# Skip sums behind the gate and up blocks of two groups, and one gated product ahead of the moments

## Chip, core and metric

The kernel runs on one core of a Trainium2 chip. The metric is the time of one execution on the device in microseconds; shown are the median of three runs and one execution that was profiled.

## What is computed

Two residual layers over x of shape 8 x 256 x 512 (batch, row, length), cut to what matters here:

```python
# layer 1: causal convolution of products of rows, eight rows (heads) at a time
kv  = v[:, :, :, None, :] * ctx[:, :, None, :, :]        # v = layernorm(x)
y   = irfft(rfft(kv, 2L) * rfft(k, 2L))[..., :L]         # one filter k per head row
y   = y + kv * skip                                      # skip path
x   = x + einsum('bhijl,bhil->bhjl', y, ctx)
# layer 2: shared expert plus the best two of eight experts
xf  = layernorm(x)
shared = (silu(xf @ wg.T) * (xf @ wu.T)) @ wd.T          # inner width 704
routed = sum over the top 2 of 2.5 * weight * expert(xf) # inner width 352 each
x   = x + shared + routed
```

## The kernel before

The 256 rows of each batch element are cut into four groups g = 0 to 3 of 64 rows, and each group into eight convolution stages h, so that there are 32 stages s = 8 g + h. A stage is 30 matmuls of 128 x 512 (`convolve`): every product is split into a high and a low half-precision part and summed from three matmuls. The stages of the rows overlap with the second layer of the group before: while the convolutions of group g run, TensorE also runs the six gate and up blocks (`gate_up(g - 1, m)`, m = 0 to 5; block 0 has 12 matmuls, the others 24) and later the down products (`down`).

Five engines work from five lists that are written out by hand; semaphores are the only order between them.

- TensorE (`pe`): in group g, after stages h = 6 and 7, it runs two skip sums of the group after (`skip_sum(g + 1, q)`, a matmul of fp32 with a block matrix that adds up eight heads), and then `gate_up(g - 1, h - 2)`, that is blocks 4 and 5. A skip sum waits for `skip_ready`, a gate and up block for `hm_done` of the block before it. The third and fourth value transposes of the next group (`prepare(g + 1, ...)`) come ahead of block 3, and wait through `take` until ACT has copied the first two out of their banks (`turned`).
- DVE (`dve`): multiplies the convolution by the context (`products`), adds up the heads (`total`), takes low parts (`low_parts`), and in between makes the skip product (`skip_product`), the skip term that uses the sum (`skip_term`), the gated product (`gated`: a product, then, after ACT's cast, the low part), the choice of experts (`pick`, `pairs`) and the moments of the next group's rows (`value_moments`, followed by `values`, which needs POOL's inverse root).
- ACT (`act`): silu (`gated_silu`), cast of the high part (`gated_high`), filters (`turn_filter`), high parts of the products of rows (`high_parts`).
- POOL (`pool`): products of rows (`outer(s + 2)`), low parts of some stages, the inverse root (`inverse_root`), and the scatter of rows to the experts (`send_rows`).
- SP (`sp`): issues the loads and stores, in one list.

The skip product has no buffer of its own: it is written into `hm` (even q) and `silu` (odd q), `skipped = [hm, silu]`, the same buffers that the gated block uses. In the list before, TensorE reads them in the skip sums ahead of the block whose silu overwrites them, so the block's own semaphore is enough.

After the four groups come the shared expert of the last group, the loading and splitting of the expert weights, and 39 tiles of the routed experts, each of which ends in a scatter add to the output by an indirect DMA.

Of the kernel before, what the change touches and what calls it, by code (L numbers as in the profile page):

```python
# [19 lines left out]
G = H // HG  # L20
RG = HG * NH
TG = B * RG
Q = TG // P
# [6 lines left out]
SM = -(-SFF // P)  # L30
# [28 lines left out]
def xattn_moe(nc, x, ctx, ctx_hidden, skip, krev, gate_w, shared_w, expert_w, consts, table0, zeros, out):  # L59
# [9 lines left out]
    with ExitStack() as stack:  # L69
# [3 lines left out]
        def sem(name):  # L73
            return stack.enter_context(nc.semaphore(name))
# [187 lines left out]
        skipsum_ready = sem("skipsum_ready")  # L262
# [154 lines left out]
        def half_tile(m):  # L417

            return isinstance(m, int) and m == 0
# [388 lines left out]
        def _(pe):  # L808
# [46 lines left out]
            def skip_sum(g, q):  # L855

                t = take()
                pe.wait_ge(skip_ready, Q * g + q + 1)
                nc.tensor.matmul(t, block8, skipped[q % 2][:], start=True, stop=True).then_inc(skipsum_ready, 1)
# [114 lines left out]
            for g in range(1, G):  # L974
                s0 = g * HG
                convolve(s0)
                mix_out(g - 1, range(0, 2))
                if g > 1:
                    if g == 2:
                        pe.wait_ge(shared_l, SH_PIECES)  # L980
                    down(g - 2, 0)
                mix_out(g - 1, range(2, Q))
                if g > 1:
                    for q in range(1, Q):
                        down(g - 2, q)
                convolve(s0 + 1)
                convolve(s0 + 2)
                if g == 1:
                    convolve(s0 + 3, range(0, LB - 1))
                logits(g - 1)  # L990
                gate_up(g - 1, 0)
                convolve(s0 + 3, range(LB - 1, LB) if g == 1 else range(LB))
                gate_up(g - 1, 1)
                if g == 1:
                    skip_sum(1, 0)
                    skip_sum(1, 1)
                if g == G - 1:
                    ranks(g - 1)
                convolve(s0 + 4)
                gate_up(g - 1, 2)  # L1000
                if g == 1:
                    skip_sum(1, 2)
                    skip_sum(1, 3)
                if 1 < g < G - 1:
                    prepare(g + 1, range(0, 2))
                convolve(s0 + 5)
                if g < G - 1:
                    prepare(g + 1, range(2 if g > 1 else 0, Q if g > 1 else 2))
                gate_up(g - 1, 3)
                if g == 1:  # L1010
                    prepare(g + 1, range(2, Q))
                if g < G - 1:
                    ranks(g - 1)
                for h in range(6, HG):
                    convolve(s0 + h)
                    if g < G - 1:
                        skip_sum(g + 1, 2 * h - 2 * HG + 4)
                        skip_sum(g + 1, 2 * h - 2 * HG + 5)
                        gate_up(g - 1, h - 2)
            gate_up(G - 2, SM - 2)  # L1020
            mix_out(G - 1)
            gate_up(G - 2, SM - 1)
# [93 lines left out]
        def _(act):  # L1116
# [86 lines left out]
            def gated_silu(g, m, gate=GATE):  # L1203
                act.wait_ge(gu_ready, SM * g + m + 1)
                p = slice(0, HALF if half_tile(m) else P)
                if g == 0 and m in (1, 2):
                    act.wait_ge(skipsum_ready, Q + 2 * m)
                nc.scalar.activation(silu[p, :], gate[p, :], ACT.Silu, scale=1 / WS).then_inc(silu_ready, 1)

            def gated_high(g, m):  # L1210
# [206 lines left out]
        def _(dve):  # L1417
# [65 lines left out]
            def finish(s, h, g):  # L1483

                products(s, h, g)
                total(s, h)
# [32 lines left out]
            def value_moments(g):  # L1519

                dve.wait_ge(x_in[g], 32)
                moments(x_tok[g % 3])
# [124 lines left out]
            def gated(g, m, up=UP):  # L1647
                gated_product(g, m, up)
                gated_low(g, m)
# [109 lines left out]
            for g in range(1, G):  # L1759
                s0 = g * HG  # L1760
                if g == 1:
                    products(s0, 0, g, range(0, LB - 1))
                    low_parts(s0 + 1)
                    products(s0, 0, g, range(LB - 1, LB))
                    mixed_tile(0, 0)
                    mixed_tile(0, 1)
                    mixed_tile(0, 2)
                    dve.wait_ge(outT_ready, Q * g)
                    total(s0, 0)
                    mixed_tile(0, 3)  # L1770
                    mixed_moments(0)
                    mixed_moments(0, True)
                    products(s0 + 1, 1, g, range(0, 1))
                elif g == 2:
                    low_parts(s0 + 1)
                    products(s0, 0, g)
                    mixed(g - 1)
                    add_shared(g - 2, 0)
                    total(s0, 0)
                    add_shared(g - 2, 1)  # L1780
                else:
                    low_parts(s0 + 1)
                    products(s0, 0, g)
                    mixed_tile(g - 1, 0)
                    mixed_tile(g - 1, 1)
                    mixed_moments(g - 1)
                    mixed_tile(g - 1, 2)
                    dve.wait_ge(outT_ready, Q * g)
                    total(s0, 0)
                    add_shared(g - 2, 0)  # L1790
                    mixed_tile(g - 1, 3)
                    add_shared(g - 2, 1)
                    mixed_moments(g - 1, True)
                mixed_shift(g - 1)
                low_parts(s0 + 2)
                if g > 1:
                    feed_low(g - 1)
                    add_shared(g - 2, 2)
                    add_shared(g - 2, 3)
                if g == 1:  # L1800
                    products(s0 + 1, 1, g, range(1, LB))
                    feed_low(0, range(0, 1))
                    total(s0 + 1, 1)
                    feed_low(0, range(1, 3))
                    products(s0 + 2, 2, g, range(0, 1))
                    low_parts(s0 + 3)
                    feed_low(0, range(3, Q))
                    products(s0 + 2, 2, g, range(1, LB))
                    total(s0 + 2, 2)
                else:  # L1810
                    finish(s0 + 1, 1, g)
                    low_parts(s0 + 3)
                    finish(s0 + 2, 2, g)
                low_parts(s0 + 4)
                if g == 1:
                    products(s0 + 3, 3, g, range(0, LB - 1))
                gated(g - 1, 0)
                if g == 1:
                    products(s0 + 3, 3, g, range(LB - 1, LB))
                    total(s0 + 3, 3)  # L1820
                    skip_product(1, 0)
                    skip_product(1, 1)
                    skip_term(1, 0)
                    skip_term(1, 1)
                    gated(0, 1)
                    skip_product(1, 2)
                    skip_product(1, 3)
                    pick(0)
                    value_moments(2)
                elif g == 2:  # L1830
                    finish(s0 + 3, 3, g)
                    pick(g - 1)
                    value_moments(g + 1)
                    values(g + 1)
                    gated(g - 1, 1)
                else:
                    pick(g - 1)
                    finish(s0 + 3, 3, g)
                    gated(g - 1, 1)
                for h in range(4, HG):  # L1840
                    low_parts(s0 + h + 1)
                    if h == (6 if g < G - 1 else 4):
                        pairs(g - 1)
                    finish(s0 + h, h, g)
                    if g == 1 and h == 4:
                        values(2)
                        skip_term(1, 2)
                        skip_term(1, 3)
                    if g == G - 1 and h == HG - 1:
                        expert(0, 0)  # L1850
                    if g < G - 1 and h >= HG - 2:
                        skip_term(g + 1, 2 * h - 2 * HG + 4)
                        skip_term(g + 1, 2 * h - 2 * HG + 5)
                    if g < G - 1 or h < HG - 2:
                        gated(g - 1, h - 2)
                    if g < G - 1 and HG - 3 <= h < HG - 1:
                        skip_product(g + 1, 2 * h - 2 * HG + 6)
                        skip_product(g + 1, 2 * h - 2 * HG + 7)
# [156 lines left out]
```

## Time and profile before

| | us |
|---|---|
| median of three runs | 700.07 |
| lowest and highest | 695.95, 702.88 |
| profiled execution, its time | 701.15 |
| its span, first to last instruction | 699.4 |
| TensorE busy | 650.1 |
| DVE busy | 449.6 |
| POOL busy | 350.7 |
| ACT busy | 292.3 |

Times in the rows are microseconds from the start of the span. In a timeline row the first number is the start, the second the duration, and what stands in brackets is how long the engine was idle before and what released it. A matmul is shown with its latency, so consecutive matmuls overlap in the rows.

### The profile page before, as it was taken

To read this page: it belongs to the slowest core of one execution; us is meant where nothing else is said; L and a number is where in the kernel's file an instruction comes from. 1 tells how busy PE (TensorE), PEld (TensorE's weight loads), DVE (VectorE), ACT (ScalarE), POOL (GpSimd) and SP (SyncE) were. 2 spreads that over 40 slices of the span, in tenths; PEclk is the share of its full clock that TensorE was granted. 3 is DMA by queue.
4 is the path that set the end of the run, shared out by engine and by line. 5 is a ranking of instruction groups with operands and counts; after the bars stand their busy time and mean duration, and the time that the engine had idled before them with its cause. 6 is when DMAs were issued, how large, how long until landed. Compare 5 with 4: busy or idle time off the path is not lost.

```text
span 699.4 us, 11546 instructions
## 1 busy us (share of the span) xinstructions
PE 650.1 (93%) x3475; PEld 328.7 (47%) x3476; DVE 449.6 (64%) x725; ACT 292.3 (42%) x372; POOL 350.7 (50%) x290
## 2 busy tenths in 40 slices
PE   5879878989999989999999999998979999999994
PEld 3534433434444444444444444455535555555552
DVE  4999999889987678987887778865421111222110
ACT  4347569434135444234631286534423232233221
POOL 2999899965757257676564006301232233222223
PEclk9999999999999999999999999999989999999997
DMA  6944335203327600414214659959997888888864
GB/s 194 289 130 106 96 99 120 48 24 82 137 76 148 140 15 16 137 32 85 69 29 158 267 141 327 359 130 244 226 123 124 124 136 130 132 127 134 130 90 61
DMA packets 130519, 91.57 MB, mean 131 GB/s; under 512 B 96992, under 2 KB 110816, under 8 KB 129952
## 3 DMA queue, kind: packets, MB, share of 16 engines
q1 hardware_dynamic: 121728, 71.49, 41.6%
q0 software_dynamic: 8176, 18.75, 15.4%
q10 hardware_dynamic: 576, 0.82, 0.5%
q8 instruction: 23, 0.38, 0.2%
q14 instruction: 16, 0.13, 0.1%
HBM read 46.32 MB, written 25.65 MB: 103 GB/s over the span
## 4 chain that ended last, share of the span: by engine, by line
PE 49%; DVE 22%; DMA 8%; issue 6%; ACT 5%; POOL 5%; SPq 3%; POOLq 0%; DVEq 0%; ACTq 0%
PE banks L823 14%; PE banks L824 14%; PE banks L825 14%; DVE arena L1494 3%; DVE mixT L1501 3%; POOL arena L665 3%; DMA out<-xf,ids 3%; DVE arena L1708 2%; DVE stats L1507 2%; PE banks L915 2%; DMA mixT<-x_tok 1%; DVE silu L1536 1%; PE banks L919 1%; PE banks L920 1%; DMA arena<-split_filters 1%
## 5 line engine op out<-in xcount | busy, mean ns | idle before, releaser
L665 POOL TENSOR_TENSOR arena<-arena 128x512 f32<-128x512 f32 x120 | 141.8, 1214 | 42.4 <-DVE arena L1480 22.6
L785 POOL DMA_INDIRECT out<-xf,ids x39 | 62.7, 1607 | 179.6 <-DMA out<-xf,ids 102.1
L823 PE MATMUL banks<-arena 128*128 128x512 f16 (+1 forms) x330 | 123.7, 375 | 15.5 <-DVE arena L1494 6.5
L824 PE MATMUL banks<-arena 128*128 128x512 f16 (+1 forms) x330 | 123.5, 374 | 0.0
L825 PE MATMUL banks<-arena 128*128 128x512 f16 (+1 forms) x330 | 123.4, 374 | 0.0
L823 PE MATMUL banks<-arena,normed 128*128 x312 | 97.7, 313 | 0.0
L824 PE MATMUL banks<-arena,normed 128*128 x312 | 97.7, 313 | 0.0
L825 PE MATMUL banks<-arena,normed 128*128 x312 | 97.7, 313 | 0.0
L1910 DVE SCALAR_TENSOR_TENSOR hm<-banks,silu 128x256 f32<-128x256 f32 x39 | 16.5, 424 | 120.2 <-PE banks L825 119.7
L1494 DVE TENSOR_TENSOR arena<-banks,arena 128x512 f32<-128x512 f32 x128 | 80.4, 680 | 9.8 <-PE banks L825 9.5
L1128 ACT ACTIVATE arena<-arena 128x2048 f16<-128x2048 f32 x31 | 59.1, 1905 | 54.4 <-POOL arena L665 51.6
L1501 DVE TENSOR_REDUCE mixT<-arena 128x256 f32<-128x2048 f32 x32 | 73.1, 2284 | 1.0
L693 POOL TENSOR_TENSOR arena<-arena 128x512 f16<-128x512 f32 x56 | 66.3, 1215 | 6.5 <-ACT arena L1128 6.5
L823 PE MATMUL banks<-xf,arena 128*128 128x512 f16 x176 | 66.7, 379 | 2.9 <-DVE hm L1658 2.9
L825 PE MATMUL banks<-xf,arena 128*128 128x512 f16 x176 | 66.7, 379 | 0.0
L824 PE MATMUL banks<-xf,arena 128*128 128x512 f16 x176 | 66.7, 379 | 0.0
L823 PEld LDWEIGHTS banks<-arena 128*128 128x128 f16 x330 | 32.3, 98 | 56.9 <-issue 14.6
L1121 ACT ACTIVATE arena<-arena 128x1024 f16<-128x1024 f16 x31 | 32.6, 1052 | 46.1 <-PE banks L825 29.9
L1386 ACT CAST x_tok<-hm 128x384 f16<-128x384 f32 x37 | 18.9, 511 | 78.4 <-DVE hm L1912 69.8
L823 PE MATMUL banks<-arena,mixT 128*128 x117 | 45.1, 385 | 6.6 <-DMA mixT<-x_tok 6.2
L825 PEld LDWEIGHTS banks<-arena 128*128 128x128 f16 x330 | 32.4, 98 | 37.3 <-issue 0.8
L824 PEld LDWEIGHTS banks<-arena 128*128 128x128 f16 x330 | 32.4, 98 | 35.3 <-issue 1.2
(196 smaller groups left out, 1073.3 us busy)
## 6 DMA issues: line engine op xcount, KB each, us to landing
arena<-split_filters SPq DMA_DIRECT2D x31, 256.0 KB, 3.5
arena<-in_expert_w SPq DMA_DIRECT2D x12, 544.0 KB, 8.1
stages<-in_expert_w SPq DMA_DIRECT2D x10, 544.0 KB, 4.9
arena<-in_ctx_hidden SPq DMA_DIRECT2D x4, 1024.0 KB, 7.9
arena<-in_ctx SPq DMA_DIRECT2D x8, 512.0 KB, 6.4
out<-x_tok SPq DMA_DIRECT2D x6, 512.0 KB, 5.6
x_tok<-in_expert_w SPq DMA_DIRECT2D x5, 544.0 KB
mixT<-in_expert_w SPq DMA_DIRECT2D x5, 544.0 KB, 7.7
```

The costliest lines, as they stand in the source:

```text
L665: nc.gpsimd.tensor_tensor(kv[s % 2][:, lb * COLS:(lb + 1) * COLS].rearrange("p (b j i) -> p b j i", i=NH, j=NH), v[:, a, None, :].to_broad ...
L693: nc.gpsimd.tensor_tensor(kvl[s % SPLITS][:, c], kv[s % 2][:, c], kvh[s % SPLITS][:, c], ALU.subtract).then_inc(kvl_by_pool, 1)
L785: nc.gpsimd.indirect_dma_start(out=out, out_offset=bass.IndirectOffsetOnAxis(ap=ids[slot][:, 0:1], axis=0), in_=yg[slot], in_offset=None, ...
L823: nc.tensor.matmul(dst, wh, xh, start=(k == 0), stop=False)
L824: nc.tensor.matmul(dst, wh, xl, start=False, stop=False)
L825: last = nc.tensor.matmul(dst, wl, xh, start=False, stop=(k == n - 1))
L1121: nc.scalar.activation(filt[s % 2].rearrange("p (t l) -> p t l", t=2), backward(filt_raw, 2), ACT.Copy).then_inc(filt_ready, 1)
L1128: nc.scalar.activation(kvh[s % SPLITS], kv[s % 2], ACT.Copy).then_inc(kvh_ready, 1)
L1386: nc.scalar.copy(by_token[slot][:, 0:FK * P], hm[:, 0:FK * P]).then_inc(r_hh, 1)
L1494: nc.vector.tensor_tensor(prod[:, n * COLS:(n + 1) * COLS].rearrange("p (b j i) -> p b j i", i=NH, j=NH), bank[n].rearrange("p (b j i) -> ...
L1501: nc.vector.tensor_reduce(heads(mixT)[:, :, h * NH:(h + 1) * NH], prod.rearrange("p (a j i) -> p a j i", i=NH, j=NH), AX_X, ALU.add).then_ ...
L1910: nc.vector.scalar_tensor_tensor(out=hm[:, 0:whole], in0=up[:, 0:whole], scalar=1 / WS, in1=silu[:, 0:whole], op0=ALU.mult, op1=ALU.mult)
```

## The change

The two skip sums after stages 6 and 7 of groups 1 and 2 now stand behind the gate and up block. Since they are then read later than that block, the silu of blocks 4 and 5 of groups 0 and 1 waits on ACT until the sums have read the two buffers. On DVE, in group 2, the gated product of block 1 of group 1 moves in front of the moments of group 3.

```diff
                 for h in range(6, HG):
                     convolve(s0 + h)
                     if g < G - 1:
+                        gate_up(g - 1, h - 2)
                         skip_sum(g + 1, 2 * h - 2 * HG + 4)
                         skip_sum(g + 1, 2 * h - 2 * HG + 5)
-                        gate_up(g - 1, h - 2)
...
                 if g == 0 and m in (1, 2):
                     act.wait_ge(skipsum_ready, Q + 2 * m)
+                elif g < G - 2 and m >= SM - 2:
+                    act.wait_ge(skipsum_ready, Q * (g + 2) + 2 * (m - SM + 3))
                 nc.scalar.activation(silu[p, :], gate[p, :], ACT.Silu, scale=1 / WS).then_inc(silu_ready, 1)
...
                 elif g == 2:
                     finish(s0 + 3, 3, g)
                     pick(g - 1)
+                    gated(g - 1, 1)
                     value_moments(g + 1)
                     values(g + 1)
-                    gated(g - 1, 1)
```

## Rows read from the trace of the kernel before

**Rows 1.** Page, part 1: busy time, share of the span, instructions
```profile
PE 650.1 (93%) x3475; PEld 328.7 (47%) x3476; DVE 449.6 (64%) x725; ACT 292.3 (42%) x372; POOL 350.7 (50%) x290
```

**Rows 2.** Busy time by stretch: stretch, its length, engines, TensorE clock, DMA share, GB/s
```profile
252.00:312.00 60.00, 57.59 (x277) 27.69 (x278) 50.75 (x69) 24.54 (x27) 44.88 (x41) 1.00 0.19 58
480.00:700.00 220.00, 202.92 (x1191) 117.00 (x1188) 47.74 (x113) 65.43 (x114) 62.67 (x39) 0.97 0.84 133
```

**Rows 3.** Timeline of TensorE, around its three waits
```profile
183.06 0.38 PE L825 MATMUL banks<-arena 128*128 128x512 f16 x1
185.09 1.10 PE L859 MATMUL banks<-hm,con 128*128 128x512 f32 x2 [1.64 <-DVE hm L1536]
186.02 1.02 PE L859 MATMUL banks<-silu,con 128*128 128x512 f32 x2
186.88 0.38 PE L823 MATMUL banks<-xf,arena 128*128 128x512 f16 x1
...
250.50 0.38 PE L825 MATMUL banks<-arena 128*128 128x512 f16 x1
252.92 0.39 PE L823 MATMUL banks<-xf,arena 128*128 128x512 f16 x1 [2.04 <-DVE hm L1658]
...
291.27 0.38 PE L825 MATMUL banks<-arena 128*128 128x512 f16 x1
293.14 1.10 PE L859 MATMUL banks<-hm,con 128*128 128x512 f32 x2 [1.49 <-DVE hm L1536]
```

**Rows 4.** Timeline of DVE, 179 to 204 us
```profile
179.38 0.69 DVE L1543 TENSOR_TENSOR banks<-banks,arena 128x512 f32<-128x512 f32 x1
...
182.04 0.68 DVE L1658 SCALAR_TENSOR_TENSOR hm<-banks,silu 128x512 f32<-128x512 f32 x1
...
184.86 0.75 DVE L1536 SCALAR_TENSOR_TENSOR silu<-arena,skip_col,normed 128x512 f32<-128x512 f32 x1
...
192.43 0.69 DVE L1543 TENSOR_TENSOR banks<-banks,arena 128x512 f32<-128x512 f32 x1
...
203.99 1.29 DVE L1679 SCALAR_TENSOR_TENSOR x_tok<-banks,x_tok 128x512 f32<-128x512 f32 x2 [1.28 <-PE banks L845]
```

**Rows 5.** Timelines of DVE and TensorE where TensorE follows closely
```profile
207.13 0.68 DVE L1672 SCALAR_TENSOR_TENSOR x_tok<-banks,x_tok 128x512 f32<-128x512 f32 x1
208.04 0.38 PE L915 MATMUL banks<-arena,hTh 128*128 128x512 f16 x1
...
238.30 0.69 DVE L1658 SCALAR_TENSOR_TENSOR hm<-banks,silu 64x512 f32<-64x512 f32 x1 [4.15 <-ACT silu L1208]
239.05 0.39 PE L823 MATMUL banks<-xf,arena 128*128 128x512 f16 x1
```

**Rows 6.** Timelines of DVE, POOL, ACT and TensorE around the moments of group 3
```profile
246.96 2.46 DVE L1507 BATCH_NORM_STATS2 stats<-x_tok 128x6 f32<-128x512 f32 x4
...
251.09 4.95 POOL L693 TENSOR_TENSOR arena<-arena 128x512 f16<-128x512 f32 x4
253.55 1.47 DVE L1666 TENSOR_TENSOR hTl<-hm,hTh 128x512 f16<-128x512 f32 x1 [0.69 <-ACT hTh L1217]
256.12 4.14 POOL L665 TENSOR_TENSOR arena<-arena 128x512 f32<-128x512 f32 x4
262.62 1.06 ACT L1168 COPY arena<-banks 128x512 f32<-128x512 f32 x2
262.75 0.69 DVE L1666 TENSOR_TENSOR hTl<-hm,hTh 128x512 f16<-128x512 f32 x1 [2.41 <-ACT hTh L1217]
265.46 1.04 PE L845 MATMUL banks<-con,normed 128*128 128x128 f32 x8
272.34 0.69 DVE L1658 SCALAR_TENSOR_TENSOR hm<-banks,silu 128x512 f32<-128x512 f32 x1 [1.99 <-ACT silu L1208]
...
300.80 4.51 POOL L693 TENSOR_TENSOR arena<-arena 128x512 f16<-128x512 f32 x4
```

**Rows 7.** Timeline of DVE at the start of the fourth group
```profile
303.31 0.69 DVE L1658 SCALAR_TENSOR_TENSOR hm<-banks,silu 128x512 f32<-128x512 f32 x1
312.05 0.69 DVE L1679 SCALAR_TENSOR_TENSOR arena<-banks,arena 128x512 f32<-128x512 f32 x1 [1.27 <-PE banks L845]
```

**Rows 8.** Chain that ended last; timeline of TensorE; DMA issues (KB, us to landing)
```profile
509.75 10.47 DMA mixT<-x_tok
520.35 0.61 PE L823 MATMUL banks<-arena,mixT 128*128 x1 [4.39 <-DMA mixT<-x_tok]
...
mixT<-x_tok SPq DMA_TRANSPOSE x37, 3.0
```

## The prediction

> **What bounds the kernel now.** I read the page's engine shares first: TensorE is busy for 93% of the span, DVE for 64% [rows 1]. A mean hides stages, so next the busy times by stretch: from 252 to 312 us TensorE is busy for 57.6 of 60 us and DVE for 50.8, at a granted clock of 1.00 (its upper level, 2.4 GHz); after 480 us TensorE has 203 of 220 and DVE 48 [rows 2]. So the stage that the change touches is TensorE's, with DVE close behind, and what can be won there is TensorE's idle time. The timeline of TensorE finds it: besides gaps under 0.5 us, three waits stand between 170 and 390 us [rows 3]. Matmuls follow each other every 0.22 us though each is shown with 0.38, so the true gap is from start plus 0.22 to the next start: 185.09 - 183.28 = 1.81 us (skip sum of group 3 behind the skip product), 252.92 - 250.72 = 2.20 us (block 2 of gate and up behind a gated product), 293.14 - 291.49 = 1.65 us (the skip sum again, a group later). Together 5.66 us, 0.8% of the time: the ceiling of what the change aims at.
>
> Below, s is the convolution stage, (g, m) block m of gate and up of group g, and a shift is the new time less the old one.
>
> **First swap, stages 14 and 15.** No instruction is added or removed; two skip sums (185.09 to 186.88, 1.79 us for both [rows 3]) change places with a block of 24 matmuls (24 x 0.216 = 5.18 us). After stage 15, TensorE now meets block (0,5) first. That waits for the product of block (0,4), which ended at 182.04 + 0.68 = 182.72 [rows 4]; TensorE is free at 183.28, so the wait is gone with 0.56 us to spare. Block (0,5) runs to 188.5 and the two sums to 190.25; their skip products were done by 185.6. Stage 16 starts 1.81 us earlier.
>
> Does something get late? The skip terms on DVE wait for the sums, which now end 5.2 us later in the first pair (176.8) and about 3.4 us later in the second (190.25). DVE asks at 179.38 and 192.43 [rows 4], so 2.6 and 2.2 us remain. The added wait on ACT holds the silu until the sums are read, which is when the old order released it anyway; behind it on ACT stand the cast of the high part and the next filter and high parts, none of which comes later than before. I cost it at nothing; without that cover it would be one sum, 0.9 us, per block.
>
> DVE gains nothing at 192 us, as it works without a gap there. It gains at 203.99, where it waited 1.28 us for transposes [rows 4] that stand behind stage 16 on TensorE: shift -1.28. Then TensorE falls back on DVE twice. The third down product started at 208.04, only 0.23 after the addition that it needs (207.13 + 0.68 = 207.81); DVE's -1.28 puts that at 206.53, TensorE's at 206.23, so 0.3 is lost. And block (1,1) started at 239.05, just behind the product of (1,0) (238.30 + 0.69 = 238.99) [rows 5]. That one waits for a silu behind a filter load; the load is issued behind stores that wait for DVE. All that moves by 1.28. From here TensorE's shift is -1.28.
>
> **Third part, the product of (1,1) ahead of the moments.** The choice of the new groups' experts ends when the moments start, 246.96 [rows 6]; the silu is long there. With the shift the product runs at 245.7 to 246.4, and TensorE comes for it at 249.44: the 2.20 us are gone, shift -3.48. But the moments now start behind product, cast and low part: 3 x 0.69 = 2.07 us later, +0.79 in all. On them hangs, through the inverse root, POOL's queue: low parts of stage 21 (251.09), outer product 23 (256.12); then ACT's high parts 23, its cast for (1,2), and the copies of the turned values (262.62) [rows 6]. All come 0.79 later: the first copy ends at 263.95. The second pair of value transposes on TensorE needs that bank. It ran at 265.46 [rows 6]; TensorE would now be there at 261.98 and has to wait until 263.95. So of 2.20 us some 2 are lost again, and the shift behind it is about -1.45. DVE waits longer for the same cast (2.41 us before, some 4.5 now), but had 2.0 us of idle time at the next silu, so it comes back to about -1.28.
>
> What POOL's low parts will take is not certain: four took 4.95 us here, with a DVE low part at 1.47 us beside them, and 4.51 us elsewhere [rows 6]. I keep 4.95, the rows of this place; 4.51 would give 0.4 back. The Trainium skill (SBUF — State Buffer, section Who interferes with whom) says that a DVE instruction with two SBUF inputs and a GpSimd instruction that reads SBUF exclude each other. By that rule the moved low part no longer meets POOL's batch, and the sum would be 3.5 us in place of the 3.05 below.
>
> **Second swap, stages 22 and 23.** The same as the first. The margins are the same to 0.1 us, and the gap of 1.65 us is gone: shift -3.1 at stage 24. DVE stays at -1.28: its next product (303.31) waits for a silu that ACT takes behind high parts, which wait for POOL. At 312.05 its wait of 1.27 us for transposes goes [rows 7]: -2.55. TensorE once more meets the addition 0.1 us early: -3.05. No wait of TensorE over 0.7 us follows until 480 us, and the expert loads start behind the last sum of stage 31, so they move along.
>
> **Sum.** -1.28 (first swap), -0.17 (third part), -1.6 (second swap): -3.05 us. The profiled execution has a span of 699.4 and a time of 701.15; that becomes 698.1. The median of the three runs is 700.07, 1.1 below the profiled one, so I predict 697.0.
>
> **Rivals.**
> - A, as above: -2.3 to -3.5, chance 0.50.
> - B, the wait only moves: TensorE no longer waits for the skip product but for the gated product in front of it. For: the product had only 0.56 us to spare, and third part and first swap both end in a later wait. Against: DVE's work ahead of it is unchanged. If the product comes 1.8 us later, each swap gives nothing; then 0 to -2, 698 to 700. Chance 0.20.
> - C, more comes back: POOL's batch at 4.51, or the value transposes find their bank earlier. -3.5 to the ceiling of 5.66: 694.4 to 696.5. Chance 0.12.
> - D, slower: a collision at the start of the expert tiles. There TensorE waited 4.39 us for a transfer of hidden values that took 10.47 us where the median is 3.0 [rows 8], while DMA is 84% busy [rows 2]. DVE and TensorE arrive with shifts 0.5 us apart, so the queues meet otherwise; one more such transfer is 7.5 us late. It decides as soon as it is later than the tile's work that TensorE has in hand plus the 3.05 won. 7.5 - 3.05 = +4.4: 704.5. Nothing in the rows says that it comes. Chance 0.10.
> - E, the reverse: the 4.39 us wait goes with the rest: -7.4, 692.6. Chance 0.08.
>
> **How the numbers follow.** The three runs before lie 7 us apart (695.95 to 702.88), so their median carries some 2 us of its own either way. A alone, with that, is 694.5 to 699.8; B and C add a little on both sides, D above 701 and E below 693 are left out. Range 693.0 to 701.0. One per cent is 7 us, about what a measurement here can tell from no change. Faster by more needs E: 0.07. Slower by more needs D with a slow median: 0.03. Within: 0.90.
>
> **What would show it.** No wait in front of the skip sums after stages 15 and 23 and none in front of block (1,2); a new wait of about 2 us of TensorE in front of the second pair of value transposes of group 3; DVE without idle time before its third mixed tile in both groups; DVE's low part of (1,2) waiting 4 to 5 us; the moments before POOL's root 0.8 us later. Wrong would be: a wait for the gated product in front of blocks (0,5) or (1,5), DVE waiting for a skip sum, or a time that differs in the tiles behind 480 us.

## The result, and the profile after

The changed kernel takes 695.18 us (median of 14 runs, 692.59 to 697.41) against 699.01 us for the kernel before in the same rounds (14 runs, 695.95 to 702.88): a ratio of 0.9956, with a 95% interval of 0.9936 to 0.9975. By the ratio that is 3.1 us less (1.7 to 4.5 by the interval; the two medians lie 3.8 us apart), within one per cent, and inside the range. The forecast was 697.0 us, 3.05 less. As a time it was 1.8 us too high, of which 1.1 is the median before, which is that much lower in these rounds than the one from which the forecast was worked out.

The engine shares hardly move, as a saving of 0.4% would have it; TensorE has the same work as in [rows 1] in a span of 692.1 us. Page of the changed kernel, part 1:

```profile
PE 650.0 (94%) x3475; PEld 328.0 (47%) x3476; DVE 450.4 (65%) x725; ACT 292.2 (42%) x372; POOL 347.4 (50%) x290
```

The three waits that carried the sum are looked for in TensorE's timeline of the changed kernel, which answers to [rows 3]; a row without a bracket is one that waited for nothing worth showing. The prediction counts a gap from 0.22 us after the start of the matmul before, which gives 0.15 to 0.17 us more than the bracket; where its numbers are answered, the gap counted its way is given too.

```profile
183.56 0.38 PE L825 MATMUL banks<-arena 128*128 128x512 f16 x1
183.78 0.38 PE L823 MATMUL banks<-xf,arena 128*128 128x512 f16 x1
188.96 1.02 PE L859 MATMUL banks<-hm,con 128*128 128x512 f32 x2
190.67 0.38 PE L823 MATMUL banks<-arena 128*128 128x512 f16 x1
...
207.25 0.39 PE L915 MATMUL banks<-arena,hTh 128*128 128x512 f16 x1 [0.44 <-DVE x_tok L1674]
...
238.63 0.39 PE L823 MATMUL banks<-xf,arena 128*128 128x512 f16 x1 [0.22 <-DVE hm L1660]
...
250.29 0.38 PE L823 MATMUL banks<-xf,arena 128*128 128x512 f16 x1
...
262.61 0.38 PE L825 MATMUL banks<-arena 128*128 128x512 f16 x1
264.38 1.14 PE L845 MATMUL banks<-con,normed 128*128 128x128 f32 x8 [1.40 <-ACT arena L1168]
...
290.51 0.38 PE L823 MATMUL banks<-xf,arena 128*128 128x512 f16 x1
295.69 1.02 PE L859 MATMUL banks<-hm,con 128*128 128x512 f32 x2
...
313.20 0.38 PE L920 MATMUL banks<-arena,hTh 128*128 128x512 f16 x1
313.88 0.39 PE L915 MATMUL banks<-arena,hTh 128*128 128x512 f16 x1 [0.31 <-DVE x_tok L1674]
```

Block (0,5) follows stage 15 without a gap (183.56, 183.78), the two sums behind it follow the block, and blocks (1,2) at 250.29 and (1,5) at 290.51 wait for nothing either. The new wait stands in front of the value transposes at 264.38, but with 1.40 us (264.38 - 262.83 = 1.55 counted the prediction's way, where it had 263.95 - 261.98 = 1.97).

On DVE (rows of before in [rows 4], [rows 5] and [rows 6]), timeline of the changed kernel:

```profile
182.66 0.68 DVE L1660 SCALAR_TENSOR_TENSOR hm<-banks,silu 128x512 f32<-128x512 f32 x1
193.06 0.69 DVE L1545 TENSOR_TENSOR banks<-banks,arena 128x512 f32<-128x512 f32 x1
203.38 1.29 DVE L1681 SCALAR_TENSOR_TENSOR x_tok<-banks,x_tok 128x512 f32<-128x512 f32 x2
237.88 0.69 DVE L1660 SCALAR_TENSOR_TENSOR hm<-banks,silu 64x512 f32<-64x512 f32 x1 [4.50 <-ACT silu L1210]
246.54 0.68 DVE L1660 SCALAR_TENSOR_TENSOR hm<-banks,silu 128x512 f32<-128x512 f32 x1
248.52 2.47 DVE L1509 BATCH_NORM_STATS2 stats<-x_tok 128x6 f32<-128x512 f32 x4
263.88 0.69 DVE L1668 TENSOR_TENSOR hTl<-hm,hTh 128x512 f16<-128x512 f32 x1 [4.73 <-ACT hTh L1219]
289.61 0.68 DVE L1660 SCALAR_TENSOR_TENSOR hm<-banks,silu 128x512 f32<-128x512 f32 x1
310.34 0.69 DVE L1681 SCALAR_TENSOR_TENSOR arena<-banks,arena 128x512 f32<-128x512 f32 x1
```

The idle 1.28 us at the mixed tile (203.38) is gone, and so is the 1.27 us a group later (310.34). The skip term at 193.06 waits for nothing, and the wait for the cast at 263.88 grew from 2.41 to 4.73 us. Counted from stage 14, the moments start 0.95 us later than before (248.52 - 163.93 = 84.59 against 246.96 - 163.32 = 83.64); about 0.8 was predicted.

**Where the time went.** The profiled execution took 693.85 us, 7.3 less than the one of before, but only part of that is the change's. I cut each span at two marks of the trace, the first matmul of stage 14 and the start of the last pair of output transposes of the fourth group (TensorE's timeline, of before and then of after):

```profile
163.32 0.38 PE L823 MATMUL banks<-arena 128*128 128x512 f16 x1
...
395.20 1.25 PE L845 MATMUL banks<-con,mixT 128*128 128x128 f32 x8 [0.35 <-DVE x_tok L1679]
```

```profile
163.93 0.38 PE L823 MATMUL banks<-arena 128*128 128x512 f16 x1
...
393.00 1.25 PE L845 MATMUL banks<-con,mixT 128*128 128x128 f32 x8 [0.35 <-DVE x_tok L1681]
```

The stretch between them is cut once more at DVE's product of block (1,0), its only 64x512 product there: A is from stage 14 to that product (before: 238.30 - 163.32 = 74.98; after: 237.88 - 163.93 = 73.95), B from there to the end of the stretch. Of the 7.3 us, 2.8 lie in the stretch and 5.1 behind it, in the expert tiles; ahead of stage 14 the changed kernel took 0.6 more. The runs below show that the part behind it lasts between 298 and 304 us by execution; the one of before that was shown had the longest.

| us | stretch | A | B | behind |
|---|---|---|---|---|
| before | 231.88 | 74.98 | 156.90 | 304.2 |
| after | 229.07 | 73.95 | 155.12 | 299.1 |
| after less before | -2.81 | -1.03 | -1.78 | -5.1 |

### The profile page after: what moved, and what is told of

It is laid out like the page before. It is cut to its first block, busy times and chain, and to the rows that moved or that the text cites. A ratio compares the mean times of both kernels' runs of the same rounds, so it can differ in the third digit from the quotient of the medians.

```text
span 692.1 us, 11550 instructions
## 1 busy us (share of the span) xinstructions
PE 650.0 (94%) x3475; PEld 328.0 (47%) x3476; DVE 450.4 (65%) x725; ACT 292.2 (42%) x372; POOL 347.4 (50%) x290
## 4 chain that ended last, share of the span: by engine, by line
PE 44%; DVE 23%; issue 8%; POOL 8%; DMA 7%; ACT 5%; SPq 4%; POOLq 1%; DVEq 0%; ACTq 0%
PE banks L823 13%; PE banks L824 13%; PE banks L825 13%; POOL arena L665 4%; DVE arena L1496 4%; DMA out<-xf,ids 3%; DVE mixT L1503 3%; DVE stats L1509 2%; DVE arena L1710 2%; PE banks L915 2%; POOL arena L693 1%; ACT hTh L1219 1%; POOL pair_rows L716 1%; DVE silu L1538 1%; DVE arena L1482 1%
## 5 line engine op out<-in xcount | busy, mean ns | idle before, releaser
L665 POOL TENSOR_TENSOR arena<-arena 128x512 f32<-128x512 f32 x120 | 139.4, 1193 | 42.8 <-DVE arena L1482 30.0
```

What stands on the lines that cost most here:

```text
L665: nc.gpsimd.tensor_tensor(kv[s % 2][:, lb * COLS:(lb + 1) * COLS].rearrange("p (b j i) -> p b j i", i=NH, j=NH), v[:, a, None, :].to_broad ...
```

## Experiments

My theory: each swap takes away one wait of TensorE (the first shortens stretch A by 1.28 us, the second stretch B by 1.6), and the moved product takes one away that comes back at the value transposes, so that it is worth nothing. The rivals: the moved product carries part of the gain; the gain is one of the expert tiles; the gated product only just comes in time; POOL's shorter batch decides. Runs e1 to e4 shared one set of runs of before, as did e5 to e8 and e9 to e12.

**e1 and e2: the two halves of the change.** e1 is the changed kernel with

```diff
-                    gated(g - 1, 1)
                     value_moments(g + 1)
                     values(g + 1)
+                    gated(g - 1, 1)
```

and e2 is the kernel before with only that move made.

> Both swaps of skip sums and block, the gated product left behind the moments as before. Measured by the stretch of TensorE from the first matmul of stage 14 to the second pair of the last output transposes: 231.9 us in the kernel before, 229.1 with the whole change. Theory (the swaps carry nearly all, the third part gives back what it wins): the wait of 2.0 us in front of block (1,2) is there again, no wait in front of the second pair of value transposes, stretch 229.1 to 229.4, time 2.5 to 3 us under before. Rival (the third part is worth its whole wait of 2.2 us): stretch 231 or more, time under 1 us from before.

> The gated product of block 1 ahead of the moments alone, skip sums as before. Theory: block (1,2) starts without a wait, 2.2 us earlier; the moments start 1.6 to 2.1 us later, and TensorE meets them at the second pair of value transposes with a new wait of 1.3 to 2 us; stretch 231.2 to 231.9 (0 to 0.7 us shorter), time not distinguishable from before. Rival (whole gain): stretch 229.7, time 2.2 us under before. Rival (slower by the late moments): stretch over 232.5.

e1: 694.18 us, ratio 0.9962 (0.9939 to 0.9986). e2: 698.07 us, ratio 1.0009 (0.9987 to 1.003). The swaps carry the change; for the move alone no gain shows. TensorE's timeline of e1 has the wait in front of block (1,2) again, with its old size:

```profile
252.50 0.39 PE L823 MATMUL banks<-xf,arena 128*128 128x512 f16 x1 [2.05 <-DVE hm L1660]
```

In e2 it is gone, and the timeline shows where it went, to the transposes and to the skip sum (1.98 where before had 1.49):

```profile
266.35 1.14 PE L845 MATMUL banks<-con,normed 128*128 128x128 f32 x8 [1.39 <-ACT arena L1168]
...
294.62 1.10 PE L859 MATMUL banks<-hm,con 128*128 128x512 f32 x2 [1.98 <-DVE hm L1536]
```

B is 156.83 against 156.90 in e2, and 155.18 in e1 against 155.12 after: the move gains 0.06 to 0.07 us, where 0.17 was predicted.

In the changed kernel the move does bring TensorE forward for a while. Counted from the product of (1,0), the mixed tile's last transposes start at 308.64 - 237.88 = 70.76 us in after and at 309.19 - 237.87 = 71.32 in e1, 0.56 earlier. Then TensorE has to wait for DVE's addition at 313.88 (a gap of 313.88 - 313.42 = 0.46 us), while e1 comes to the same place without a gap and starts only 0.07 us later, counted the same way:

```profile
313.73 0.38 PE L920 MATMUL banks<-arena,hTh 128*128 128x512 f16 x1
313.94 0.38 PE L915 MATMUL banks<-arena,hTh 128*128 128x512 f16 x1
```

DVE starts that addition at 313.14 - 237.88 = 75.26 us in after and at 313.20 - 237.87 = 75.33 in e1, so it sets this point in the changed kernel, and what TensorE won ahead of it is lost.

**e9 and e10: one swap each.** Only for one value of g (1 in e9, 2 in e10) does the block stand ahead of the sums, and ACT's wait with it; the move on DVE is not made. The edit of e9 against the kernel before:

```diff
+                    if g == 1:
+                        gate_up(g - 1, h - 2)
                     if g < G - 1:
                         skip_sum(g + 1, 2 * h - 2 * HG + 4)
                         skip_sum(g + 1, 2 * h - 2 * HG + 5)
+                    if g < G - 1 and g != 1:
                         gate_up(g - 1, h - 2)
...
+                elif g == 0 and m >= SM - 2:
+                    act.wait_ge(skipsum_ready, Q * (g + 2) + 2 * (m - SM + 3))
```

> Only the skip sums of group 2 (behind stages 14 and 15) stand behind their block; those of group 3 and the moments as before. Theory (the first swap wins at most 1.3 us, and gives back what block (1,1) waits for its product behind a filter load, 0.2 to 1.05 us in the profiles so far): no wait in front of the sums after stage 15, 2.0 us in front of block (1,2), 1.5 us in front of the sums after stage 23, stretch 230.6 to 231.7 us. Rival (what TensorE wins here it loses in front of the sums of group 3): that wait 2.2 us or more and the stretch 231.8 or more.

> Only the skip sums of group 3 (behind stages 22 and 23) stand behind their block; the rest as before. Theory (this swap is worth its whole wait of 1.65 us, less 0.1 to 0.3 at the next down product): the waits of 1.6 us after stage 15 and 2.0 us in front of block (1,2) as before, none after stage 23, stretch 230.2 to 230.5 us. Rival (DVE, not the order, held TensorE there): a wait in front of block (1,5), stretch 231.5 or more. In the second profile of the kernel before, block (1,2) ran at a lower granted clock behind its wait and was 1.7 us longer; if that comes here, it is added.

One execution each: e9 699.19 us, e10 694.09 us. Most of the difference between the two is not the swaps': their spans differ by 4.9 us, of which 2.9 lie behind the stretch (301.3 and 298.4 us), 1.5 ahead of stage 14 and 0.5 in the stretch. Within the stretch the two add up:

| us | A | B |
|---|---|---|
| without first swap (before, e4, e10, e2) | 74.98, 74.84, 74.92, 75.21 | |
| with it (after, e5, e12, e1, e9; e3, e6, e8 below) | 73.95, 74.77, 72.97, 74.52, 73.65; 73.32, 73.96, 74.06 | |
| without second swap (before, e9, e2) | | 156.90, 156.91, 156.83 |
| with it (e1, e10) | | 155.18, 155.17 |
| second swap and move (after, e5, e12) | | 155.12, 155.12, 155.07 |

The second swap is worth 1.73 us (156.90 - 155.17) and the same to 0.01 us wherever it is made. The first is worth 0.2 to 2.0, by execution. The B of e4, 158.61, is left out of the table; what is in it stands below. TensorE's timeline of e10 keeps the wait of the swap that isn't made, and the one in front of block (1,2):

```profile
185.59 1.10 PE L859 MATMUL banks<-hm,con 128*128 128x512 f32 x2 [1.64 <-DVE hm L1541]
...
253.37 0.39 PE L823 MATMUL banks<-xf,arena 128*128 128x512 f16 x1 [2.03 <-DVE hm L1663]
```

**e4, e5 and e12: before and after once more, unchanged.** They ask what one execution says.

> The kernel before once more, unchanged. The profiled execution with the change was 7.3 us shorter than the one before it, of which 2.8 us lie in the stretch of stages 14 to 31 and some 5 us behind it, among the expert tiles, where a wait of TensorE of 4.4 us for a transfer of hidden values is not seen any more. Theory (that part differs from execution to execution): the second profile of the same kernel has another wait there, the part behind the last output transposes 300 to 306 us long. Rival (the change did it): again 304.2 within 0.5 us, with a wait of 4 us or more.

> The changed kernel once more, unchanged, on the same chip and in the same rounds as the split product below. Expected 0.4 to 0.5% under the kernel before; stretch of stages 14 to 31 again 229.1 us, with the wait of 1.4 us in front of the second pair of value transposes. A stretch or a wait that differs by over 0.5 us would show how far one profile can be trusted.

> The changed kernel once more, beside the runs above and in the same rounds. Expected 0.4 to 0.6% under the kernel before, stretch 229.1 to 229.9 us (229.07 and 229.89 so far), the difference again that of the wait in front of block (1,1).

e5: 693.5 us, ratio 0.9934 (0.9911 to 0.9958). e12: 693.65 us, ratio 0.9944 (0.9914 to 0.9973). e4: 700.22 us in one execution. The stretch of the changed kernel is 229.89 us in e5 and 228.04 in e12, where about 229.1 was expected. TensorE's wait at block (1,1) is 0.22 us in after, 1.05 in e5, and none in e12. Timeline of TensorE in e5, then in e12:

```profile
237.82 0.39 PE L823 MATMUL banks<-xf,arena 128*128 128x512 f16 x1 [1.05 <-DVE hm L1660]
...
263.57 1.14 PE L845 MATMUL banks<-con,normed 128*128 128x128 f32 x8 [1.40 <-ACT arena L1168]
```

```profile
238.57 0.38 PE L823 MATMUL banks<-xf,arena 128*128 128x512 f16 x1
...
263.75 1.14 PE L845 MATMUL banks<-con,normed 128*128 128x128 f32 x8 [0.83 <-ACT arena L1168]
```

What varies is the load of the filter of stage 20. SP issues it, ACT's copy of the filter waits for it, and the silu that the product of (1,0) needs stands on ACT behind that copy. Its row in the chain that ended last (start, duration), in before and then in e5:

```profile
224.85 8.46 DMA arena<-split_filters
```

```profile
222.70 9.38 DMA arena<-split_filters
```

Counted from stage 14, SP issues this load at 61.45 to 61.59 us in the four executions without the first swap, and at 60.10 to 60.53 (mean 60.25) in the eight with it, e3, e6 and e8 below among them (e7 and e11, which change what stands ahead of it, are left out): 61.53 - 60.25 = 1.28 us earlier. From the issue to the copy it then takes 8.41 to 8.65 us without the swap and 7.87 to 9.40 with it. The copy starts 4.97 us before the product of (1,0) in all twelve (4.98 in e8), so what varies in A is when this load is issued and how long it takes.

e4 shows something else: block (1,2), after its wait of 1.97 us, had matmuls 0.43 us apart where the others have 0.22. TensorE's timeline of e4, then busy times of the same stretch of before and of e4 (stretch, its length, engines, granted clock, DMA share, GB/s):

```profile
252.55 0.39 PE L823 MATMUL banks<-xf,arena 128*128 128x512 f16 x1 [1.97 <-DVE hm L1658]
...
253.35 0.63 PE L823 MATMUL banks<-xf,arena 128*128 128x512 f16 x1
```

```profile
252.50:257.90 5.40, 4.98 (x24) 2.27 (x25) 4.68 (x7) 4.40 (x6) 5.32 (x5) 1.00 0.00 0
```

```profile
252.50:257.90 5.40, 5.35 (x17) 2.11 (x18) 4.69 (x6) 4.39 (x6) 5.32 (x6) 0.68 0.00 0
```

The granted clock is 0.68 in place of 1.00: part of the block ran at the lower level, 1.2 GHz, and it took 7.04 us instead of 5.36. So in this execution the place of the wait, which the change takes away, cost 1.7 us more than the wait's length. That happened in one of the five executions that had the wait (before, e4, e1, e9 and e10, with 1.97 to 2.05 us); no run shows whether the wait set it off. Another pause gives a second count: near 96 us TensorE waits 2.34 or 2.35 us for DVE in every one of the fourteen executions, and in five of them (e2, e4, e5, e8, e9) several matmuls right behind it are 0.43 us apart too.

**e7: is the gated product in time?** The low part of the next group's first stage, 2.28 us of DVE, is put ahead of the gated product of block 4; the work is the same, only its order on DVE differs.

```diff
-                    low_parts(s0 + h + 1)
+                    if g == G - 1 or h < HG - 1:
+                        low_parts(s0 + h + 1)
...
+                    if g < G - 1 and h == HG - 2:
+                        low_parts(s0 + HG)
```

> The whole change, but the low part of the first stage of the next group (2.28 us on DVE) stands ahead of the gated product of block 4 in place of behind it, so that this product ends 2.28 us later; DVE does the same work. Theory (the swap pays only as long as the product of block 4 is done when TensorE comes, with 0.5 us to spare): new waits of 1.6 to 1.8 us in front of blocks (0,5) and (1,5), released by the product, and the stretch back at 231.3 to 232.1 us, as if nothing had been swapped. Rival (the spare time is larger, or the wait is hidden elsewhere): waits under 1 us and a stretch under 230.5 us.

One execution, 697.28 us. TensorE now waits for the gated product in both groups; its timeline:

```profile
186.59 0.39 PE L823 MATMUL banks<-xf,arena 128*128 128x512 f16 x1 [1.65 <-DVE hm L1660]
...
294.74 0.39 PE L823 MATMUL banks<-xf,arena 128*128 128x512 f16 x1 [1.87 <-DVE hm L1660]
```

The stretch is 231.80 us, that of before (231.88): a product that is 2.28 us later takes back all that the swaps give. That is rival B as it was priced, and in the changed kernel it doesn't happen: the product of (0,4) is done at 182.66 + 0.68 = 183.34 there, 0.44 us ahead of block (0,5); 0.56 was predicted. A group later less is left: the product of (1,4) is done at 289.61 + 0.68 = 290.29, only 0.22 us ahead of block (1,5), because the move has brought TensorE forward. Without the move (e1) it is 0.69.

**e3, e6 and e8: only the product ahead of the moments.** Block (1,2) needs the product, not the low part. e3 takes the low part behind the moments, e8 behind the values too; e6 is e3 once more.

```diff
-                    gated(g - 1, 1)
+                    gated_product(g - 1, 1)
                     value_moments(g + 1)
+                    gated_low(g - 1, 1)
                     values(g + 1)
```

> The whole change, but only the product of block 1 stands ahead of the moments; its low part stands between the moments and the values, where DVE waited 1.1 us for POOL's inverse root. Theory (the new wait of 1.40 us at the value transposes is the delay of the moments by cast and low part, 1.38 us): moments 0.7 us behind the choice of experts in place of 2.0, wait at the value transposes 0 to 0.3, stretch 1.2 to 1.4 us shorter than with the change (227.7 to 227.9), time 1.3 us under it. Rival (the low part on DVE and the inverse root on POOL get into each other's way): the root takes 0.6 us longer, stretch 0.6 to 0.8 us shorter. Rival (something else then holds TensorE, the gated product of (1,4)): a wait in front of block (1,5), no shorter stretch.

> The split product once more: product of block (1,1) ahead of the moments, its low part behind them. Its stretch was 227.4 us, 1.7 us under that of the change, but its time was no lower than the change's first result within the intervals of 0.2%. Theory (the 1.7 us reach the end): 0.2% under the change run beside it. Rival (they are taken back by the expert tiles, whose transfers set the end): same time as the change, its part behind the last output transposes 1.5 us longer than that of the change in the mean of the profiles.

> The split product with the low part of block (1,1) one place later, behind the values, so that it runs on DVE beside POOL's low parts of stage 21. Theory (a DVE instruction with two inputs in SBUF and a POOL instruction that reads SBUF exclude each other): that low part takes 1.4 to 1.5 us in place of 0.69, POOL's four low parts 4.9 to 5.0 in place of 4.51, and the stretch is 0.3 to 0.8 us longer than with the low part ahead of the values (227.4). Rival (what was long in the kernel before was chance): 0.69 and 4.5 us, stretch 227.4.

e3: 694.11 us, ratio 0.9959 (0.9938 to 0.9981). e6: 692.84 us, 0.9935 (0.9909 to 0.996). e8: 696.47 us in one execution. B is 154.09, 154.07 and 154.27, that is 0.8 to 1.0 us under the change's 155.10, and the stretch 227.41, 228.03 and 228.33. In the time this does not show: e6 has 0.9935 where the change has 0.9934 in the same rounds (e5), and the intervals are 0.5% wide, 3.5 us. The rival, that the expert tiles take it back, is not borne out by the profiles: the part behind lasts 298.7 and 299.0 us in e3 and e6, and 299.1, 300.8 and 298.8 in the change's three. DVE's moments start where its product ends, the transposes wait for nothing in e3 (0.37 us in e6, 0.53 in e8), and POOL's root takes longer beside the low part (1.38 us; 1.01 without it). Timelines of DVE, POOL and TensorE in e3:

```profile
245.53 0.69 DVE L1660 SCALAR_TENSOR_TENSOR hm<-banks,silu 128x512 f32<-128x512 f32 x1
246.13 2.46 DVE L1509 BATCH_NORM_STATS2 stats<-x_tok 128x6 f32<-128x512 f32 x4
249.12 0.68 DVE L1668 TENSOR_TENSOR hTl<-hm,hTh 128x512 f16<-128x512 f32 x1
...
249.29 1.38 POOL L698 TENSOR_TENSOR rstd<-var_eps,minus_half 128x4 f32<-128x4 f32 x1 [12.08 <-DVE var_eps L1515]
...
262.35 1.14 PE L845 MATMUL banks<-con,normed 128*128 128x128 f32 x8
```

**e11: the filter of stage 20 (28 in the last group) asked for first.** e3 with one more edit: SP issues this load ahead of the store and the context load of the next group, where it stood behind them.

```diff
                 if g >= 2:
+                    load_filter(s0 + 4)
                     sp.wait_ge(base_ready, Q * (g - 1))
...
-                load_filter(s0 + 4)
+                if g == 1:
+                    load_filter(s0 + 4)
```

> The split product (e3), and in groups 2 and 3 SP issues the load of the filter of stage 20 (28) ahead of the store of the finished rows and of the context load, not behind them. Theory (block (1,1) waits for the gated product of (1,0), that for a silu which stands on ACT behind the filter of stage 20, whose load takes 8.4 to 9.4 us beside the other transfers): the load takes 3 to 5 us, ACT turns the filter 4 us or more earlier, DVE's idle time of 4.5 us in front of that product goes to under 1, no wait in front of block (1,1); stretch 226.5 to 227.3 us, time 0 to 1 us under the split product. Rival (the rows of group 3, now loaded later, arrive late for the moments): a wait of DVE for x ahead of the moments and a stretch over 228 us.

e11: 690.66 us (689.49 to 692.45), ratio 0.9896 (0.9864 to 0.9928), 3 us under the change in the same rounds (e12, 693.65). The intervals of the two ratios still overlap a little. The load is issued first, ACT's copy no longer waits for it, and DVE's product of (1,0), which waited 4.50 us in after, has no bracket. Timelines of SP, ACT and DVE in e11:

```profile
222.19 0.37 SPq L434 DMA_DIRECT2D arena<-split_filters  x1
223.01 1.33 SPq L450 DMA_DIRECT2D out<-x_tok  x2
...
227.58 1.06 ACT L1123 ACTIVATE arena<-arena 128x1024 f16<-128x1024 f16 x1 [2.10 <-PE banks L827]
...
232.76 0.69 DVE L1662 SCALAR_TENSOR_TENSOR hm<-banks,silu 64x512 f32<-64x512 f32 x1
```

A falls to 69.45, 4.5 us under the 73.95 of after, but the stretch only to 226.47, 0.9 to 1.6 us under e3 and e6: the product is then ready before TensorE asks for it, and TensorE sets the stretch. Against the change's stretches (228.04 to 229.89 in its three executions) it is 1.6 to 3.4 us, which is what the 3 us of the medians would have it.

## Why the prediction was right, and where it was not

**First swap: the steps on TensorE and DVE held.** The wait goes with the product in time, no skip term waits, DVE's idle time at the mixed tile goes, and what hangs on DVE moves by 1.28 us: SP's issue of the filter did so, in the mean of twelve executions. **"All that moves by 1.28" failed in its last link.** It carried the shift from the issue to the product over a load whose duration I took as fixed. The load takes 7.87 to 9.40 us by execution, so the product that block (1,1) needs comes 0.2 to 2.0 us earlier, 1.1 in the mean (74.99 - 73.90 over the four and the eight executions), in place of 1.28. The mean itself can't be told from 1.28 with this scatter; what failed is the fixed duration. The loss at the third down product (at 207.25) was 0.59 us counted the prediction's way (207.25 - 206.66), where it had 0.3; it changed nothing where block (1,1) then waited for the product, as in after and e5.

**Third part: the place of the new wait was right, its size was not.** The term "I keep 4.95" for POOL's batch was mis-sized: it took 4.52. Timeline of POOL in after:

```profile
252.66 4.52 POOL L693 TENSOR_TENSOR arena<-arena 128x512 f16<-128x512 f32 x4
```

The batch is 0.43 us shorter, and the transposes' gap is 1.55 us in place of 1.97, 0.42 less: that one term is the whole miss. The Trainium skill's rule that was weighed there (SBUF — State Buffer, section Who interferes with whom) was nearer than the row I kept: where DVE's low part no longer lies beside the batch (after, e2, e3, e5, e7) it takes 4.51 or 4.52 us, where it does (before, e4, e1) 4.95. What the rule was to add to the sum did not come, though: it gave 3.5 us, and the move alone is worth 0.06 to 0.07 us in B (e2, e1 against after).

**The step behind it failed: "TensorE once more meets the addition 0.1 us early".** With the shorter batch TensorE stood 0.46 us early at 313.88 and lost that to DVE. In e1, without the move, it loses nothing there. That the third part still came out near its 0.17 us is luck: two misses, of 0.43 us on POOL and about 0.4 at the addition, took each other away. The 0.17 was also loosely added, as 2.20 - 1.97 is 0.23.

**Second swap: right in its size,** 1.73 us where 1.6 was predicted. "The margins are the same to 0.1 us" did not hold: 0.44 us are left ahead of block (0,5) and 0.22 ahead of (1,5).

**Sum.** -1.1, -0.07 and -1.73 make -2.9 us; the prediction had -3.05, with misses of either sign in its three terms, and the first rounds measured -3.1 (-4.5 to -1.7). The mean of the three ratios of the change is 0.9945, -3.8 us. Whether the 0.9 us between that and the pieces is more than chance stays open. e4's block at the lower clock is one thing that the sum did not have; how often it comes, five executions can't tell.

**The rivals.** Rival A is what happened. Rival B is a real mechanism, priced rightly (e7), whose condition isn't met. Rival C's premise, the shorter batch, came true without its gain. Rivals D and E both rested on a single row: the wait of 4.39 us at the start of the tiles [rows 8]. It is 2.44 us in e4, the same kernel, and no such wait for a transfer in after is over 0.55 us there, so its size belongs to an execution, not to the kernel. The tile part after was 5.1 us shorter than in the profile of before, as rival E had it, but the change's three comparisons show only 3.1 to 4.6 us for the whole execution.

## What to carry to other kernels

Carry a shift along a dependence chain only as far as its durations repeat; a transfer queued behind others passes on the shift of its issue and adds its own scatter, here ±0.8 us. To read a gain of one or two microseconds from executions that scatter by seven, cut the span at marks that both kernels have, and compare the pieces over several executions: B of the changed kernel repeated to 0.05 us (155.07 to 155.12) where its times lay up to 8 us apart. When a wait is removed and comes back, look for the part of the moved work that the waiting engine doesn't need; and when an engine waits for a small load, look at what was issued ahead of it in its queue.

## What was not expected of the hardware

- A 256 KB load issued behind 512 KB transfers took 7.9 to 9.4 us, where the median of the three filter loads around it is 3.5 to 4.1 (DMA issues from 205 to 245 us, in before, after and e5); issued first (e11), it was not waited for.
- TensorE idled for 1.97 us and then ran part of a block at 1.2 GHz once (e4), and not after the four other pauses, of 2.03 to 2.05 us, at that place. Behind the pause of 2.34 to 2.35 us near 96 us the same happened in five of fourteen executions; the granted clock was 0.69 from 100 to 104 us in e9, and 1.00 in before.
- In e8 DVE's low part lay inside POOL's batch and only POOL was slower, where 1.4 to 1.5 us had been expected for DVE: 5.03 us for the batch against 4.52, and 0.68 for the low part, which had taken 1.47 beside the batch in before [rows 6]. Which of two engines is held is thus not settled by their meeting alone. Timelines of POOL and DVE in e8:

```profile
252.53 5.03 POOL L693 TENSOR_TENSOR arena<-arena 128x512 f16<-128x512 f32 x4
253.62 0.68 DVE L1668 TENSOR_TENSOR hTl<-hm,hTh 128x512 f16<-128x512 f32 x1
```
